# First expert layer in three f16 passes, with new orders on every engine and the first group's x loaded ahead

## The edit

Layer 1's weights arrive transposed. ScalarE sums their absolute values per hidden unit (`e1_abs`), VectorE makes a scale of the sum (`scales1`), ScalarE scales (`e1_cols`), TensorE turns them (`e1_turn`), ScalarE writes an f16 copy (`e1_hi`) and VectorE the f16 rest (`e1_lo`). The turned activations are split likewise into `x_hi` (ScalarE) and `x_lo` (VectorE). Layer 1 is then three f16 matmuls that add up in PSUM, and its eviction undoes the scale. The batch norm columns come with the first weights, x of group 0 is a transfer of its own ahead of its adj, and the small rows go out on ScalarE's queue. All four orders are new.

```diff
             sp.dma_start(packed[:, 0:PACK_FIRST], pack[:, 0:PACK_FIRST]).then_inc(s.w_landed, 16)
-            sp.dma_start(tok_in[0][:, :], tok[0]).then_inc(s.tok0_landed, 16)
-            sp.dma_start(rows_sb[:, :], rows).then_inc(s.rows_landed, 16)
+            sp.dma_start(tok_in[0][:, 0:GB * P], tok[0][:, 0:GB * P]).then_inc(s.x0_landed, 16)
+            sp.dma_start(tok_in[0][:, GB * P:], tok[0][:, GB * P:]).then_inc(s.tok0_landed, 16)
...
+                if name == "e1_turn":
...
+                    pe.wait_ge(s.e1_scaled, i + 1)
+                    for e in range(NE // 2):
+                        mm = pe.transpose(E1_PSUM[i][:, e, :], half_of(e1t, i)[:, e, :], ident[:, :])
+                    mm.then_inc(s.e1_turned, 1)
                 if name == "L1":
                     g, e = divmod(i, NE)
                     if i == 0:
-                        pe.wait_ge(s.e1_landed, 16)
-                        pe.wait_ge(s.c_ready, 1)
+                        pe.wait_ge(s.e1_hi_ready, 2)
+                        pe.wait_ge(s.e1_lo_ready, 2)
...
-                    pe.matmul(Z1[:, i % 2, :], e1[:, e, :], xt[g % 2][:, :], start=True, stop=True).then_inc(s.z1_done, 1)
+                    pe.matmul(Z1[:, i % 2, :], e1_hi[:, e, :], x_hi[g % 2][:, :], start=True, stop=False)
+                    pe.matmul(Z1[:, i % 2, :], e1_lo[:, e, :], x_hi[g % 2][:, :], start=False, stop=False)
+                    if e == 0:
+                        pe.wait_ge(s.x_lo_ready, g + 1)
+                    pe.matmul(Z1[:, i % 2, :], e1_hi[:, e, :], x_lo[g % 2][:, :], start=False, stop=True).then_inc(s.z1_done, 1)
...
+                if name == "e1_abs":
+                    act.wait_ge(s.e1_landed, 16)
+                    for e in range(NE):
+                        done = act.activation(e1_abs[:, e, :], e1t[:, e, :], ACT.Abs, accum_out=sums1[:, e:e + 1])
+                    done.then_inc(s.e1_summed, 1)
+                if name == "e1_cols":
+                    act.wait_ge(s.u1_ready, 1)
+                    for e in range(i * NE // 2, (i + 1) * NE // 2):
+                        done = act.activation(e1t[:, e, :], e1t[:, e, :], ACT.Copy, scale=u1_col[:, e:e + 1])
+                    done.then_inc(s.e1_scaled, 1)
+                if name == "e1_hi":
+                    act.wait_ge(s.e1_turned, i + 1)
+                    act.activation(half_of(e1_hi, i), E1_PSUM[i], ACT.Copy).then_inc(s.e1_hi_ready, 1)
...
+                if name == "x_lo":
...
+                    dve.tensor_tensor(x_lo[g % 2][:, :], bank("c", g)[:, :], x_hi[g % 2][:, :], ALU.subtract
+                                      ).then_inc(s.x_lo_ready, 1)
...
 PE_ORDER = order("""
-    warm.5 wprep warm.40 turn.0 warm.6 mix.0 warm.4 zmix.0 mlp1.0 warm.10 mlp2.0 c_row.0 c_row.1 c_row.2 c_row.3
-    turn.1 zmlp.0 e2_turn.0 mix.1 e2_turn.1 warm.2 zmix.1 mlp1.1 turn.2 x1_turn.0 warm.6 mix.2 mlp2.1 mlp1.2
-    x_turn.0 zmix.2 zmlp.1 L1.0 router.0 L1.1 L1.2 L2.0 L1.3 L1.4 mlp2.2 rw_turn.0 L1.5 L1.6 route.0 L2.1 zmlp.2
...
+    warm.7 wprep warm.29 e2_turn.0 warm.2 turn.0 warm.7 mix.0 c_row.0 warm.4 mlp1.0 c_row.1 warm.4 turn.1 mlp2.0
+    zmix.0 e2_turn.1 zmlp.0 mix.1 c_row.2 c_row.3 mlp1.1 turn.2 warm.1 e1_turn.0 zmix.1 mix.2 x1_turn.0 mlp2.1
+    e1_turn.1 zmix.2 x_turn.0 mlp1.2 zmlp.1 L1.0 router.0 L1.1 mlp2.2 L1.2 L2.0 rw_turn.0 L1.3 L1.4 route.0 L2.1
...
 ACT_ORDER = order("""
-    w_copy exp.0 mix.0 lin1.0 exp.1 lin2.0 exp.2 e2.0 mix.1 e2.1 lin1.1 x1t.0 mix.2 lin2.1 exp.3 xt.0 lin1.2 h1.0
...
+    w_copy exp.0 e1_abs mix.0 exp.1 lin1.0 lin2.0 e2.0 exp.2 mix.1 e2.1 e1_cols.0 lin1.1 e1_hi.0 e1_cols.1 mix.2
+    x1t.0 lin2.1 e1_hi.1 xt.0 lin1.2 h1.0 ex.0 h1.1 lin2.2 h1.2 rw_t.0 h1.3 h1.4 route.0 h1.5 h1.6 x1n.1 h1.7 xt.1
...
 DVE_ORDER = order("""
-    consts w_centre stats_a.0 xw.0 fsum.0 stats_a.1 bn weigh.0 b3 probs.0 stats_a.2 pt.0 stats_a.3 xw.1 fsum.1 xw.2
-    xw.3 fsum.2 weigh.1 leaky1.0 bn2 probs.1 weigh.2 leaky2.0 c_row fsum.3 pt.1 stats_z.0 gain.0 probs.2 x1.0
-    stats_c.0 pt.2 leaky1.1 x1n.0 weigh.3 leaky2.1 probs.3 feat.0 stats_z.1 gain.1 leaky1.2 logit.0 x1.1 rw.0
...
+    consts bn w_centre stats_a.0 xw.0 fsum.0 weigh.0 bn2 stats_a.1 probs.0 xw.1 fsum.1 pt.0 stats_a.2 weigh.1 b3
+    probs.1 leaky1.0 xw.2 pt.1 fsum.2 leaky2.0 weigh.2 scales1 stats_z.0 probs.2 gain.0 x1.0 pt.2 leaky1.1 stats_c.0
+    c_row e1_lo.0 x1n.0 leaky2.1 e1_lo.1 x_lo.0 feat.0 leaky1.2 logit.0 stats_z.1 rw.0 leaky2.2 gain.1 x1.1 h2.0
+    stats_c.1 h2.1 shift.1 h2.2 h2.3 h2.4 stats_a.3 x_lo.1 xw.3 feat.1 h2.5 stats_z.2 logit.1 fsum.3 h2.6 rw.1
+    gain.2 x1.2 h2.7 weigh.3 stats_c.2 h2.8 h2.9 probs.3 out.0 shift.2 h2.10 pt.3 leaky1.3 h2.11 x_lo.2 feat.2 h2.12
```

More of the change, by code:

```diff
@@ L31 @@
 _at = 0
-for _name, _width in (("wt", P), ("w1", P), ("a", 1), ("w2", P), ("w3", P), ("lng", P), ("lnb", P),
-                      ("bn", 5 * 2 * NE), ("b1", 1), ("b2", 1), ("wr", NE), ("br", NE)):
+for _name, _width in (("wt", P), ("w1", P), ("a", 1), ("bn", 5 * 2 * NE), ("w2", P), ("w3", P), ("lng", P), ("lnb", P),
+                      ("b1", 1), ("b2", 1), ("wr", NE), ("br", NE)):
     PACK[_name] = slice(_at, _at + _width)
@@ L36 @@
 PACK_WIDTH = _at
-PACK_FIRST = PACK["a"].stop
+PACK_FIRST = PACK["bn"].stop
+RANGE_1 = 2.0 ** -5
 class Signals:
@@ L49, in __init__ @@
         self.w_landed = new("w_landed")
-        self.rows_landed = new("rows_landed")
+        self.x0_landed = new("x0_landed")
         self.pack_landed = new("pack_landed")
@@ L76, in __init__ @@
         self.feat_ready = new("feat_ready")
+        self.x_lo_ready = new("x_lo_ready")
         self.router_done = new("router_done")
@@ L94, in __init__ @@
         self.e2_turned = new("e2_turned")
+        self.e1_scaled = new("e1_scaled")
+        self.e1_turned = new("e1_turned")
+        self.e1_hi_ready = new("e1_hi_ready")
+        self.e1_lo_ready = new("e1_lo_ready")
         self.xt_ready = new("xt_ready")
@@ L101, in __init__ @@
         self.y_done = new("y_done")
+        self.rows_landed = new("rows_landed")
         self.top_done = new("top_done")
@@ L107, in __init__ @@
         self.ex_done = new("ex_done")
-        self.s_ready = new("s_ready")
+        self.e1_summed = new("e1_summed")
+        self.u1_ready = new("u1_ready")
+        self.s1u_ready = new("s1u_ready")
         self.t_ready = new("t_ready")
@@ L137, in __init__ @@
         self.rw_hi_ready = new("rw_hi_ready")
+        self.s_ready = new("s_ready")
+        self.iu1_ready = new("iu1_ready")
         self.bn_var = new("bn_var")
@@ L149, in __init__, with build @@
         self.halves_zero = new("halves_zero")
-def build(nc, tok, pack, rows, e1_in, e2t_in, eo_in, out):
+def build(nc, tok, pack, rows, e1t_in, e2t_in, eo_in, out):
     with ExitStack() as ctx:
@@ L186, in build @@
         b3_parts = sb("b3_parts", [3, P], BF16)
-        e1 = sb("e1", [P, NE, P])
+        e1t = sb("e1t", [P, NE, P])
+        e1_abs = sb("e1_abs", [P, NE, P], BF16)
+        sums1 = sb("sums1", [P, NE])
+        u1_col = sb("u1_col", [P, NE])
+        s1u_col = sb("s1u_col", [P, NE])
+        e1_hi = sb("e1_hi", [P, NE, P], F16)
+        e1_lo = sb("e1_lo", [P, NE, P], F16)
         e2t = sb("e2t", [P, NE, P])
@@ L229, in build @@
         x1n = sbs(2, "x1n", [P, GB, P])
-        xt = sbs(2, "xt", [P, N])
+        x_hi = sbs(2, "x_hi", [P, N], F16)
+        x_lo = sbs(2, "x_lo", [P, N], F16)
         residual = sbs(G, "residual", [P, N])
@@ L258, in build @@
                 ("z", 3): (s.x1t_ready, 3)}
-        W_PSUM, C_PSUM, WARM_PSUM = Z1[:, 0, 0:3 * P], Z1[0:NE, 0, 0:P], Z1[:, 1, :]
+        W_PSUM, C_PSUM, WARM_PSUM = Z1[:, 0, 0:3 * P], Z1[0:NE, 0, 0:P], Y[:, :]
+        E1_PSUM = [Z1[:, 1 - h, :].rearrange("p (e h) -> p e h", h=P) for h in range(2)]
         E2_PSUM = Z2[:, :, :].rearrange("p k (e h) -> p (k e) h", h=P)
@@ L297, in _ @@
             sp.dma_start(flat(eo), eo_in).then_inc(s.eo_landed, 16)
-            sp.dma_start(flat(e1), e1_in).then_inc(s.e1_landed, 16)
+            sp.dma_start(flat(e1t), e1t_in).then_inc(s.e1_landed, 16)
             sp.dma_start(tok_in[2][:, :], tok[2]).then_inc(s.tok2_landed, 16)
@@ L332, in stage @@
                     if g == 0:
-                        pe.wait_ge(s.tok0_landed, 16)
+                        pe.wait_ge(s.x0_landed, 16)
                     pe.wait_ge(s.pt_ready, g + 1)
@@ L412, in stage @@
                     mm.then_inc(s.e2_turned, 1)
+                if name == "e1_turn":
+                    if i == 0:
+                        pe.wait_ge(s.w_ready, 1)
+                    if i == 1:
+                        pe.wait_ge(s.c_ready, 1)
+                    pe.wait_ge(s.e1_scaled, i + 1)
+                    for e in range(NE // 2):
+                        mm = pe.transpose(E1_PSUM[i][:, e, :], half_of(e1t, i)[:, e, :], ident[:, :])
+                    mm.then_inc(s.e1_turned, 1)
                 if name == "L1":
@@ L448, in _ @@
         def _(act):
```

(80 more changed lines are left out.)

## The computation

```python
# attention block, on layernorm(x)
Wh = h @ W
e = leaky(Wh @ a, 0.2)                      # one factor per token
scores = softmax(blocks * e[..., None])     # per 64x64 block of adj
out = scores @ Wh
y = leaky(out @ W1 + b1, 0.01); y = leaky(y @ W2 + b2, 0.01); y = y @ W3 + b3
x = x + layernorm(y + out) * ln_g + ln_b
# expert block, on layernorm(x): 8 experts, 128 x 128 weights
w = softmax(mean_over_batch(x) @ Wr + br)   # one weight per position and expert
h = relu(bn1(x @ W1[e] + b1[e]))            # layer 1
h = relu(bn2(h @ W2[e] + b2[e]))            # layer 2
y = h @ Wo[e] + bo[e]                       # layer 3
x = x + sum_e w[..., e] * y[e]
```

## The kernel as it stood

| | |
|---|---|
| time, median of 3 runs | 150.06 us (150.0 to 150.36) |
| the profiled execution's own time | 149.94 us |
| its span on the slowest core (core 1) | 148.1 us; all cores 146.7 to 148.1 |
| TensorE busy | 140.0 us, 95% of the span |
| VectorE, ScalarE, GpSimd busy | 88.6, 55.2 and 29.7 us |
| HBM read and written | 3.60 and 1.05 MB |

### Its profile

One profiled execution on the slowest core, in us unless ns is written; L12 is line 12 of the kernel. 1 busy time (PEld: TensorE's weight loads), 2 busy tenths in 40 slices (PEclk: granted clock), 3 DMA queues, 4 the chain that ended last, 5 costly groups with the idle time before them and its releaser, 6 DMA issues.

```text
span 148.1 us, 1680 instructions; the slowest of 8 cores (146.7 to 148.1 us)
## 1 busy us (share of the span) xinstructions
PE 140.0 (95%) x514; PEld 69.0 (47%) x514; DVE 88.6 (60%) x282; ACT 55.2 (37%) x124; POOL 29.7 (20%) x37
## 2 busy tenths in 40 slices
PE   6999897699999999999999999999999999999991
PEld 1543552486664455453455454544444444444440
DVE  5749899979979958974244338926503224521441
ACT  3103024243494856064162735561332450235200
POOL 5269395302202023220003006200003000000000
PEclk9999999689999999999999999999999999999999
DMA  4899000000000000000010000000010000100001
GB/s 143 173 320 299 39 0 0 4 0 0 0 0 0 4 4 0 0 0 0 0 69 2 4 0 0 0 0 0 19 52 2 0 0 0 71 4 0 0 0 71
DMA packets 1896, 4.75 MB, mean 32 GB/s; under 512 B 216, under 2 KB 352, under 8 KB 1888
## 3 DMA queue, kind: packets, MB, share of 16 engines
q1 hardware_dynamic: 1888, 4.65, 10.3%
HBM read 3.60 MB, written 1.05 MB: 31 GB/s over the span
## 4 chain that ended last, share of the span: by engine, by line
PE 74%; DVE 11%; DMA 7%; issue 3%; SPq 3%
PE Z L423 19%; PE Y L442 19%; PE Z L433 19%; DMA tok_in<-in_tok_dram 7%; PE Z L406 2%; PE F L344 2%; DVE xw L557 2%; PE F L355 1%; PE F L360 1%; DVE factor L560 1%; DVE pt L592 1%; PE F L367 1%; DVE stat_a L531 1%; PE F L391 1%; PE F L384 1%
## 5 line engine op out<-in xcount | busy, mean ns | idle before, releaser
L708 DVE SCALAR_TENSOR_TENSOR h<-Z,neg_t,route 128x512 f32<-128x512 f32 x32 | 23.8, 750 | 40.4 <-PE Z L433 36.1
L521 ACT ACTIVATE h<-Z,t_col,s_col 128x512 f32<-128x512 f32 x32 | 24.9, 777 | 36.9 <-PE Z L423 35.8
L423 PE MATMUL Z<-xt,e 128*128 128x512 f32 x64 | 32.3, 604 | 0.0
L433 PE MATMUL Z<-h,e 128*128 128x512 f32 x64 | 31.4, 595 | 0.0
L442 PE MATMUL Y<-h,eo 128*128 128x512 f32 x64 | 31.3, 599 | 0.0
L320 PE MATMUL Z<-steady 128*128 128x512 bf16 x73 | 18.8, 409 | 1.5 <-DVE steady L690 1.5
L433 PEld LDWEIGHTS Z<-h,e 128*128 128x128 f32 x64 | 11.8, 190 | 13.5 <-issue 12.7
L442 PEld LDWEIGHTS Y<-h,eo 128*128 128x128 f32 x64 | 11.7, 190 | 12.6 <-issue 12.0
L423 PEld LDWEIGHTS Z<-xt,e 128*128 128x128 f32 x64 | 11.2, 190 | 9.9 <-issue 9.1
L320 PEld LDWEIGHTS Z<-steady 128*128 128x128 bf16 x73 | 7.5, 104 | 10.1 <-issue 2.4
L756 POOL TENSOR_TENSOR residual<-residual,y_bias 128x512 f32<-128x512 f32 x4 | 5.1, 1268 | 29.6 <-ACT y_bias L509 16.8
(11 more groups left out here) (139 smaller groups left out, 153.0 us busy)
## 6 DMA issues: line engine op xcount, KB each, us to landing
tok_in<-in_tok_dram SPq DMA_DIRECT2D x4, 384.0 KB, 8.5
out_dram<-out_sb SPq DMA_DIRECT2D x4, 256.0 KB, 2.0
e2t<-in_e2t_dram SPq DMA_DIRECT2D x1, 512.0 KB, 8.0
eo<-in_eo_dram SPq DMA_DIRECT2D x1, 512.0 KB, 9.1
e<-in_e_dram SPq DMA_DIRECT2D x1, 512.0 KB, 10.2
packed<-in_pack_dram SPq DMA_DIRECT2D x1, 305.0 KB, 6.0
packed<-in_pack_dram SPq DMA_DIRECT2D x1, 128.5 KB, 2.2
rows_sb<-in_rows_dram SPq DMA_DIRECT2D x1, 8.0 KB
```

What stands on the lines that cost most here:

```text
L423: pe.matmul(Z1[:, i % 2, :], e1[:, e, :], xt[g % 2][:, :], start=True, stop=True).then_inc(s.z1_done, 1)
L433: pe.matmul(Z2[:, i % 2, :], e2[:, e, :], h1[d][:, :], start=True, stop=True).then_inc(s.z2_done, 1)
L521: act.activation(h1[d][:, :], Z1[:, i % 2, :], ACT.Relu, bias=t_col[:, 0, e:e + 1], scale=s_col[:, 0, e:e + 1]).then_inc(s.h1_ready, 1)
L708: dve.scalar_tensor_tensor(by_batch(h2[d]), Z2[:, i % 2, :].rearrange("p (b q) -> p b q", q=C), neg_t2[:, e:e + 1], route[g % 2][:, e, :]. ...
```

## Measured

Faster: a run takes 9.1% less time than it did.

The changed kernel takes 136.56 us (136.12 to 136.78, 4 runs) against 150.07 us for the kernel before in the same session: a ratio of 0.9093, interval 0.9066 to 0.9119. That is 13.5 us faster, 3.9 us beyond the forecast of 140.5 and just outside its range. Every time here is the median over executions in which both halves of the chip ran alike; in one execution each of two of the experiments one half ran slower, and these two are left out.

What follows compares the result with a forecast made beforehand. TensorE was taken to bound the kernel from layer 1 on, VectorE ahead of it. 150.06 - 7.0 (passes) - 3.5 (earlier start) + 1 (ramp) = 140.5 us, range 137.0 to 144.5.

Steps and rivals of the forecast that it cites:

- Three f16 passes for one f32 matmul, 7.0 us: Expert steps: three 16-bit matmuls at 0.64 us replace one f32 at 0.86, saving 0.22 us in each of 32 steps.
- Layer 1 starts 3 to 4 us earlier: Stretch ahead of layer 1: less VectorE work and an earlier mix copy bring its start forward; 3.5 us in the sum.
- the lead at group 0's mix copy: Ahead of layer 1: ScalarE's copy, at 18.61 us before, gains 1 us at best, as ScalarE does e1_abs first.
- VectorE's net work, 5 us out and 3 us in: Ahead of layer 1: about 5 us of group 3's work moves into the expert steps; about 3 us of new stages come.
- VectorE set the pace in the kernel before: Ahead of 44.93 us VectorE was the limit, busy 17.6 of 20 us from 25 to 45, while TensorE still had filler.
- A loss of 1 us in the ramp: Ramp of the expert steps: shorter layer 1 steps cover less of the router's chain, costing about 1 us.
- The fall of the clock to 0.83 over 25 to 35 us in the kernel before: Ahead of layer 1: TensorE's granted clock of 0.83 was cited beside its filler where VectorE sets the pace; no time given.
- The way to a slower kernel: Rival: the new weight chain, some 10 us, lies whole on the path and eats the 7.0: 153 us; slower given 0.04.

## Looking back

### Why the prediction was wrong

The direction and the largest term were right; the stretch ahead of layer 1 was sized too small. The kernel gained 7.1 us from cheaper layer 1 passes and 6.3 us from an earlier start of layer 1: 150.07 - 7.1 - 6.3 = 136.7, and 136.56 was measured. Of the 3.9 us missed, 2.8 lie in that start, 1.0 in a loss that did not come and 0.1 in the passes.

- **Three f16 passes for one f32 matmul, 7.0 us: right.** From the first layer 1 matmul to the end TensorE has no gap in either kernel, and the stretch went from 100.15 to 92.99 us. With the f32 matmul alone put back in the changed kernel it was 100.11 us and the time 143.47 us. An f32 matmul of 512 columns took 0.86 us and a 16-bit one 0.213, four to one. The Trainium skill, "FP8 and Floating Point Precision", section "TensorE Precision Notes", says that true FP32 takes four passes through the array; the traces agree, 0.86 against 4 x 0.213.
- **Layer 1 starts 3 to 4 us earlier: the step that failed, 6.3 us in fact.** It was added up from the lead at group 0's mix copy (ScalarE's copy of the attention result), 1 us at best, and from VectorE's net work, 5 us out and 3 us in. Both were too small. By the medians of the eight cores the copy starts 2.0 us earlier (18.60 to 16.62; 1.1 us on the slowest core). From there to the end of group 1's second leaky, whose result TensorE's last matmuls ahead of layer 1 use, it takes 19.5 us where it took 23.0, and VectorE is busy for 18.4 us of that where it was 22.1. That VectorE set the pace in the kernel before was right, then; its work on this path was mis-sized. From the program's start to the end of that leaky VectorE was busy for 36.0 us before and is for 31.7 now, 4.3 us less and not 2. By the records about 3.6 us of group 3's work went out ahead of that leaky and only 0.9 us of new work came in, since the second half of the weights' f16 rest and the rest of the activations stand behind it in VectorE's order: 2.7 us net. And two small stages became 1.6 us shorter, as told below. The last 0.6 us lie between that leaky and layer 1. In the changed kernel TensorE has no gap from 22.2 us on, so there VectorE no longer sets the pace.
- **What moved the start.** Each thing was undone alone in the changed kernel, and the expert steps lasted 93.0 us or longer. With the batch norm columns and bias rows at their late places VectorE was busy for 19.8 us instead of 18.4 from the copy to that leaky, layer 1 started 1.9 us later, and the time was 138.74 us. With the loads as before and group 0's scores behind group 1's statistics the copy started 1.9 us later and layer 1 1.6 us later, at 138.14 us. With group 3's scores ahead of layer 1 that start was 5.0 us later, at 145.87 us. Once TensorE was kept busy in the new gap it was 3.8 us later, at 143.65 us, with VectorE busy for 21.8 us. They add up to 7.3 us with the smaller of the two figures for group 3, against 6.3 gained net of the new weight stages. The parts overlap, and the price of the new weight stages by itself was not run.
- **Small stages stretched beside GpSimd.** Two of the batch norm stages took 0.97 and 0.96 us before and 0.17 us each now, for 16 and 8 elements a partition. In the slow case GpSimd was multiplying the layer 2 weights, 25.10 to 27.14 us. With the loads as before the first of the two met such a product and took 0.97 us, the second came after it and took 0.17. The Trainium skill, "SBUF — State Buffer", section "SBUF: two separate sides", says that a VectorE instruction in a two-port mode, or one with two SBUF inputs beside a GpSimd instruction that reads SBUF, and a GpSimd instruction exclude each other: whichever starts first holds a shared pair of ports for its whole length, and the other is blocked. The trace agrees beside these products of about 1 us each. It does not beside GpSimd's power in the kernel before: that took 2.93 us by its record, from 12.02 us on, and VectorE's product `probs`, with two SBUF inputs, took its usual 0.69 us within it.
- **A loss of 1 us in the ramp, as the shorter layer 1 steps cover less of the router's chain: wrong, none was seen.** TensorE was 20.00 us busy of 20 from the first layer 1 matmul, as before. The shorter steps do cover less, but the router's chain got shorter too: the first layer 2 eviction came 7.3 us after layer 1's start, where it came 9.9 us after (38.39 to 45.66; 44.77 to 54.65), with the router's logits now ahead of group 1's statistics in VectorE's order.
- **The fall of the clock to 0.83 over 25 to 35 us in the kernel before, as a sign of waiting: a true row, but of two cores only.** The matmuls of the bias rows took 3.4 us on those two and 1.91 on the six others. With the idle time filled in the kernel before, the clock stayed at 1.00 and the time was 149.88 us, ratio 0.9972 (0.9934 to 1.0010).
- **The way to a slower kernel, the weight chain whole on the path at 153 us: did not come about.** TensorE had no gap from 22.2 us to layer 1, so none of the turned weights kept it waiting. The sums of absolute values held the mix copy back by half a us on the slowest core (its matmuls ended at 16.98, it began at 17.52).

### What to carry to other kernels

On an engine that works off a written order and is nearly always busy, count the work that stands ahead of the last link of the chain, stage by stage and by the order, and not the work of the whole phase: here that count gives 2.7 us, where the net work of the phase had been put at 2. And a stage has no fixed price: two of 0.17 us took nearly 1 us each in a place beside a GpSimd product. Before work is added to such a queue, look at whom it keeps waiting: 5 us of group 3's work cost 9 us, as it held up links of the chain and, on most cores, left TensorE waiting until its clock fell.

### What the runs showed of the hardware

- With group 3's scores ahead of layer 1, TensorE on the slowest core waited 2.9 us, and its granted clock was 0.72 over 22 to 26 us and 0.50, the level of 1.2 GHz, over 26 to 30. TensorE waited at the same place on the other cores, and the clock did not go by the length of the wait: it stayed at 1.00 on three (1.84, 1.84 and 2.64 us) and fell for shorter on four (2.13 to 2.65 us). With 13 more matmuls on ones in that wait it was 1.00 on all eight over 22 to 34 us.
- What a fall costs depends on the core on which it comes. In the kernel before it cost 1 us on each of two cores, and filling the waits ahead of it gave 0.2 us of the time by the medians, within the noise. In the run with group 3's scores in front, the core that fell furthest was the slowest, and filling the wait gave about 2 us.
- A strided sum of 512 f32 values into 64 on VectorE took 1.03 us from SBUF and 0.68 us from PSUM with the same view; a sum over neighbours in SBUF of the same size took 0.68 us as well. Reading the bank instead of the copy saved 0.35 us four times.
